# Output projection of an attention layer: token half as the outer loop, weight strip as the inner

**Profile.** The page is one execution under the profiler, slowest core; times in us unless marked ns, Lnnn a source line. Parts: engine busy times, 40 slices in busy tenths (PEclk is TensorE's granted clock), DMA queues, the critical chain, the costliest instruction groups (busy, mean ns, idle before and its releaser), DMA issues.

```text
span 2342.7 us, 22854 instructions; the slowest of 8 cores (2329.0 to 2342.7 us)
## 1 busy us (share of the span) xinstructions
PE 1368.8 (58%) x8194; PEld 787.5 (34%) x8242; DVE 680.7 (29%) x1316; ACT 466.9 (20%) x870; POOL 188.1 (8%) x208
## 2 busy tenths in 40 slices
PE   3965969989316666555521666655556952359810
PEld 2544855558303322222210332222223422124310
DVE  1000220002234444444433444444441024430032
ACT  0110001110351122222245112222220112211222
POOL 1221112211120000000012000000000110001000
PEclk9987979989655555555555555555557985579955
DMA  6999789997200000000000000000005783307533
GB/s 83 99 111 106 94 101 102 126 118 91 36 0 10 1 10 10 10 9 10 10 9 1 9 1 10 9 10 9 10 1 63 72 100 127 125 10 72 60 129 125
DMA packets 279807, 122.22 MB, mean 52 GB/s; under 512 B 236946, under 2 KB 273938, under 8 KB 275602
## 3 DMA queue, kind: packets, MB, share of 16 engines
q0 software_dynamic: 237168, 74.49, 31.4%
q1 hardware_dynamic: 42530, 46.27, 6.2%
HBM read 174.26 MB, written 20.97 MB: 83 GB/s over the span
## 4 chain that ended last, share of the span: by engine, by line
PE 49%; DVE 16%; DMA 13%; ACT 11%; issue 8%; DVEq 1%; ACTq 0%; SPq 0%; POOL 0%; POOLq 0%
PE psO L649 8%; PE psPT L626 7%; PE psS L448 7%; PE psO L510 7%; DVE abf L633 5%; ACT abf L601 5%; PE psS L479 4%; PE psO L988 4%; PE psS L581 4%; PE psO L763 3%; DVE psS L593 3%; PE psS L585 3%; DMA abf<-wq 2%; DMA abf<-wo 2%; DMA af<-x 2%
## 5 line engine op out<-in xcount | busy, mean ns | idle before, releaser
L601 ACT ACTIVATE abf<-psS 128x640 bf16<-128x640 f32 x256 | 179.9, 703 | 761.2 <-DVE psS L593 403.0
L581 PE MATMUL psS<-abf 64*128 64x512 bf16 x256 | 140.8, 587 | 293.2 <-POOL af L378 165.7
L649 PE MATMUL psO<-abf 128*64 128x128 bf16 x1280 | 182.0, 306 | 191.3 <-DVE abf L633 191.3
L593 DVE SCALAR_TENSOR_TENSOR psS<-psS,af 128x640 f32<-128x640 f32 x256 | 206.6, 831 | 151.0 <-PE psS L589 151.0
L626 PE MATMUL psPT<-abf 128*128 128x128 bf16 x1280 | 182.0, 308 | 104.1 <-DVE abf L620 104.1
L633 DVE COPY abf<-psPT 128x640 bf16<-128x640 bf16 x256 | 125.8, 491 | 325.9 <-PE psPT L626 325.9
L649 PEld LDWEIGHTS psO<-abf 128*64 128x64 bf16 x1280 | 127.7, 160 | 252.0 <-issue 252.0
L510 PE MATMUL psO<-abf 128*128 128x256 bf16 x1536 | 174.1, 277 | 25.3 <-DMA abf<-wv 24.6
L518 DVE CAST abf<-psO 128x256 bf16<-128x256 f32 x96 | 40.8, 425 | 495.3 <-PE psO L510 495.3
L448 PE MATMUL psS<-abf 128*128 128x256 bf16 (+1 forms) x1008 | 170.4, 331 | 10.3 <-DMA abf<-wk 9.5
L510 PEld LDWEIGHTS psO<-abf 128*128 128x128 bf16 x1536 | 151.9, 99 | 47.7 <-issue 27.9
(11 more groups left out here) (115 smaller groups left out, 1037.1 us busy)
## 6 DMA issues: line engine op xcount, KB each, us to landing
abf<-wk POOLq DMA_DIRECT2D x32, 512.0 KB, 7.7
abf<-wq POOLq DMA_DIRECT2D x32, 512.0 KB, 8.7
abf<-wv POOLq DMA_DIRECT2D x16, 1024.0 KB, 9.8
abf<-qscr SPq DMA_DIRECT2D x16, 512.0 KB, 4.2
af<-x SPq DMA_DIRECT2D x8, 1024.0 KB, 6.9
abf<-wo POOLq DMA_DIRECT2D x16, 512.0 KB, 6.7
abf<-wt POOLq DMA_DIRECT2D x16, 512.0 KB, 6.7
y1scr<-af SPq DMA_DIRECT2D x8, 1024.0 KB, 4.8
```

What stands on the lines that cost most here:

```text
L581: t.matmul(psap(psS[sb], 0, [[1, 512]]), lhs, kT[kch][krs:krs + 64, w0:w0 + 512], start=True, stop=(n == 1), tile_position=tp)
L593: tok_t = OP("V", lambda v, sb=sb, hh=hh: v.scalar_tensor_tensor(out=psap(psS[sb], 0, [[1, 640]]), in0=psap(psS[sb], 0, [[1, 640]]), scala ...
L601: tok_e = OP("S", lambda s, sb=sb, h=h, k=k: s.activation(pbuf[k][:, :], psap(psS[sb], 0, [[1, 640]]), ACT.Exp, scale=-1.0, accum_out=dsum ...
L649: ins = t.matmul(psap(psO[ob], slot * 128, [[1, 128]], row0=orow, nrows=64), vT[vch][:, h2 * 64:(h2 + 1) * 64], ptsb[ptb][:, i5 * 128:(i5 ...
```

**Old kernel.**

| | before |
|---|---|
| median of 3 runs | 2349.97 us (2349.66 to 2350.87) |
| profiled execution, own time | 2344.24 us |
| its span, slowest core | 2342.7 us (all cores 2329.0 to 2342.7) |
| TensorE matmul busy | 1368.8 us (58%) |
| VectorE busy | 680.7 us (29%) |
| ScalarE busy | 466.9 us (20%) |
| output projection, matmuls of L763 | 1784.7 to about 1910.4 us, 115.8 us busy |
| loads of Wo | 16, 512 KB each as landed |

**Computes.**

```python
x = L0_attn_x                       # (1, 8192, 2048) float32
# attention: q, k, v = x @ Wq, x @ Wk, x @ Wv; windows of 512 tokens, 32 heads of 64
    return out.reshape(B, T, H * D) @ Wo
...
x = _layernorm(x + _L0_attn_ref(x, L0_attn_Wq, L0_attn_Wk, L0_attn_Wv, L0_attn_Wo,
                                L0_attn_dog_params, L0_attn_sinks), axis=-1)
x = _layernorm(x + _L0_ffn_ref(x, L0_ffn_weight, L0_ffn_lora_A, L0_ffn_lora_B,
                               L0_ffn_router_w), axis=-1)
```

**Modification.** The two loops of the output projection change places: the token half n is now outside and the strip o inside. The load of a strip moves with the strip loop, so each strip is loaded once for each half, 32 loads in all. The PSUM bank is chosen by the strip's parity, and the buffer is released after the one block of 16 matmuls that used it. The order of the evictions follows; the code after the loop is unchanged.

```diff
-        for o in range(NCH):
-            b = o % 2
-            tok_w = OP("G", lambda g, o=o, b=b: g.dma_start(
-                out=bap(REG + 6400 + b * 2048, [[128, 16], [1, 128]]),
-                in_=bass.AP(wo_in, o * 128, [[DM, 128], [DM * 128, 16], [1, 128]])),
-                deps=[wsb_free[b]] + (attn_done if o < 2 else []), dma="dG")
-            last_mm = None
-            for n in range(2):
-                pb = (o * 2 + n) % 2
+        for n in range(2):
+            for o in range(NCH):
+                b = o % 2
+                tok_w = OP("G", lambda g, o=o, b=b: g.dma_start(
+                    out=bap(REG + 6400 + b * 2048, [[128, 16], [1, 128]]),
+                    in_=bass.AP(wo_in, o * 128, [[DM, 128], [DM * 128, 16], [1, 128]])),
+                    deps=[wsb_free[b]] + (attn_done if (n, o) in ((0, 0), (0, 1))
+                                          else []), dma="dG")
+                pb = o % 2
+                last_mm = None
                 for pair in range(16):
                     last_mm = OP("T", lambda t, pair=pair, n=n, b=b, pb=pb: t.matmul(
                         psap(psO[pb], 0, [[1, 512]]),
...
                 psO_free[pb] = tok_ev
                 wo_ev[(o, n)] = tok_ev
-            wsb_free[b] = last_mm
+                wsb_free[b] = last_mm
```

**After the run.** Slower: a run takes 4.2% more time than it did.

| | before | after |
|---|---|---|
| median of all runs | 2352.36 us (10 runs) | 2455.65 us (10 runs) |
| ratio after / before | | 1.0415, 95% interval 1.038 to 1.0451 |
| profiled execution's span, slowest core | 2342.7 us | 2453.8 us |
| spans, mean of the eight cores | 2338.0 us | 2441.8 us |
| first to last matmul start of the output projection, mean of the cores | 122.5 us | 215.3 us |

The change makes the kernel slower by about 98 us (2352.36 x 0.0415), inside the predicted range of 2405 to 2470 us. The ratio is taken over the undisturbed runs: now and then one die runs at a lower clock and the time is some per cent longer (2423.98 us in one run of before, 2512.72 us in one of after).

The account below looks back on a forecast made before the run. With two buffers, DMA round trips were taken to bound the output projection: 12.8 us per two strips, 31 x 6.4 us plus about 7 us makes 205 us, 79 us more than now; forecast 2429 us, range 2405 to 2470.

Parts of the forecast that it names:

- the order of the blocks would gain and cost nothing: Behind the output projection's loop: nothing gained, since the layer norm's transposes stay queued on TensorE after all 32 blocks.
- two strips share a round of issue, landing and one block: Output projection with two buffers: strip k+2 is issued when block k ends; 12.8 us a round, 6.4 us a strip.
- overlapping loads would land later: Wo loads in the output projection: 7.5 us from issue to landing, where a strip now takes 6.7 us.
- the clock would fall part of the time: TensorE in the output projection, busy just over half the time: 4.5 us a block instead of 3.45 us.
- the stage would take 205 us, 79 us more: Output projection: 31 x 6.4 us and about 7 us of last block and tail, 205 us in all.
- The way to the other side: Output projection: overlapping loads deliver a strip every 3.5 us, latency hidden, 3.5 us saved, 2346 us; faster given 0.01.

**Why the prediction was right.**

The cause of the 98 us is the round trip of a load, laid open, and with it the lower clock behind each wait: the output projection grew from 122.5 to 215.3 us. The strip of Wo now serves one block of 16 matmuls instead of two; with two buffers a load can only start when a block ends, and 0.5 us to the issue, 6.7 us to landing and 0.25 us to the first matmul are then longer than the one block, 3.45 us at full clock, that can hide them. With four buffers, and the same 32 loads in the same order, the kernel took 1.0079 of the time before instead of 1.0415, and the stage 132.5 us instead of 215.3 us. That is the main cause, shown by taking it away. The four buffers lay elsewhere in SBUF, which was not tested alone.

- That the order of the blocks would gain and cost nothing: right. The prediction held that the layer norm's transposes stand behind all 32 blocks in TensorE's queue. With the loops as before and the strip loaded twice into the two buffers the stage took 216.9 us; with the loops exchanged and each strip loaded once the kernel took 1.0003 of the time before.
- That two strips share a round of issue, landing and one block: right in form, and the chain of waits shows it step for step. The forecast round was 12.8 us, the measured one 13.63 us.
- That overlapping loads would land later, 7.5 us instead of 6.7 us: wrong. The step was carried over from the query projection, where loads took 10.55 to 12.93 us at a DMA share of 1.28 to 1.46. Here the share was 0.77 to 0.80, and the median load took 6.7 us as before, 6.75 us in the rounds of the chain.
- That the clock would fall part of the time, a block taking 4.5 us: right in kind, too small. The block behind a wait took 6.0 us, since TensorE stood 4.1 to 4.5 us in nearly every round and its clock was at the lower of the two levels, 1.2 GHz, for most of that block. The rows behind the forecast were also read loosely: where the clock was 0.66 TensorE was busy for 6.91 of 10 us, not just over half the time. The block was mis-sized by 1.5 us a round, the landing by 0.75 us the other way. The two errors offset each other in part and leave 0.8 us a round, 13 us in 16 rounds, which is nearly all that the forecast of the stage is short. That the landing's error brought the sum nearer is luck: with 6.75 us to landing and the forecast block of 4.5 us the same sum gives 68 us more, not 79. With 6.75 us, a block of 6.05 us and 0.75 us around them the round is 13.55 us, and 16 rounds make 217 us.
- That the stage would take 205 us, 79 us more: 92.8 us more were measured as the mean of the eight cores. The rest of the loss is not a mechanism of the change that the runs show: in the profiled execution of after the stage begins 7.8 us late, and with the strip loaded twice in the old loop order it did not. There the eight cores took on average 94.8 us more than before, and their stage 94.4 us more.
- The way to the other side, a strip every 3.5 us with its latency hidden: right to be given no weight. Two buffers brought a strip every 6.8 us, and even four only every 4.2 us, and they ended 0.8% above the time before.

How much of the loss is the clock can only be estimated. By the block's length it is 2.4 us in a round (6.05 us against 3.63 us), about 39 us in 16 rounds. But with 16 matmuls of no use behind every second block, which held the clock near 1.00, the stage became only 17 us shorter (198.1 us), because the loads then took 1.2 us longer to land. Why they did is open.

The page "TensorE: Matmul & The Clock Gate" of the Trainium skill, section "HAM oscillation — how this bites in real kernels", describes a pattern like this one: a tile's matmuls are shorter than the wait for the next load, so every tile begins at the low clock. The trace agrees that the matmuls behind each wait begin at the low clock, 0.52 in the first 5 us and 1.00 in the next 5 us, with 0.74 to 0.77 over the stage; it differs in that the two blocks between two waits take some 9.5 us here, longer than the wait of 4.1 to 4.5 us. The page "DMA: Bandwidth & Descriptors" of the Trainium skill, section "Rules for kernel authors", says to issue a load early and wait for it late; with four buffers the loads can be issued earlier, and the runs show what that is worth here, 83 us of the stage.

**What to carry to other kernels.**

When a loop exchange halves the work that each loaded tile serves, compare that work with the load's whole round trip, from the last reader of the buffer over issue and landing to the next matmul, and not only with the bytes: with two buffers the round is that trip plus one block. The DMA share was a hint here: 0.8 while TensorE waited for loads, where four buffers reached 1.41. Doubling the buffers gave back 83 of the 93 us with the traffic as it was; loading each strip once, into 16 buffers, gave back all of it. Where TensorE stands in every round, read the price of the block behind the wait from rows at the low clock (here 6.0 us instead of 3.6 us), and do not carry a landing time from a stage whose DMA share is far higher: here that was 0.75 us a round too much.

**What the runs showed of the hardware.**

- One load of 512 KB (1 MB read as float32) took 6.7 us (median) from issue to landing on GpSimd's queue at 71 to 77 GB/s per core, and 11.3 us with up to four in flight, at 128 GB/s. With a buffer for every strip the first half ran at 145 GB/s on the slowest core, and the median load took 14.7 us.
- Matmuls whose result nobody reads made the stage 17 us shorter. I had expected 35 to 40 us; the loads' landing grew from 6.7 us to about 8 us at the same time.
- With each strip loaded once, all eight cores ran these matmuls side by side from 1850 to 1889 us with a granted clock of 1.00, TensorE busy for 38.8 to 39.0 of the 39 us.
